# A graph network on one core: the node stage of the next quad runs between the table tiles of the present one

### Which function is being tuned?

```python
# end of the first layer, per node
agg = sums / jnp.maximum(cnt, 1.0)[:, None]
z = jnp.concatenate([x, agg], axis=1)
return jax.nn.relu(z @ W2a + b2a) @ W2b + b2b
...
# the second layer
for l in range(L):                                     # L = 3
    ht = jnp.einsum('nd,rdo->nro', h, W_rel[l])        # the table: 16 rows of messages per node
    h_rel = jax.ops.segment_sum(ht[src, etype], dst, num_segments=n) + h @ W_loop[l] + b_rel[l]
    z = (h @ W_gat[l]).reshape(n, H, DH)               # and attention heads
    el = jnp.sum(z * attn_l[l], axis=-1)
    er = jnp.sum(z * attn_r[l], axis=-1)
    ...                                                # softmax over the edges of a node
    hc = jnp.concatenate([h_rel, h_gat], axis=1) @ W_fuse + b_fuse
    if l == 0:
        gate = jax.nn.sigmoid(jnp.concatenate([hc, avg], axis=1) @ W_gate + b_gate)
        hc = hc * gate
    h = jax.nn.relu(hc)
```

### What was edited?

In the first layer the node stage of quad q+1 is cut into steps, and each engine runs these between the table tiles of quad q; the same is done in layers 1 and 2 with the node stage of the layer before. The features of a quad stay in SBUF (`H0`, `H1`, two buffers each) and go straight into the table's matmuls; they are still stored to `hT_d`, which the node stage loads one layer later. Node steps use PSUM banks 6 and 7. The gate is worked out only in the first layer, and in the others ScalarE applies the ReLU on the way out of PSUM. The last node stage runs one quad ahead of the normalisation A2, which takes the features from SBUF. Relation weights, attention weights and node weights have semaphores of their own and are loaded at different points. All engines but GpSimd have the three layers written out in place of a loop, with the quads of these stages written out too. The diff is cut; every new step begins with a return for q == NQ, which is not shown.

```diff
         AQ = [aq, carve([4, D])]
+        H0 = [tC, tD]
+        H1 = AQ
...
@@ SyncE @@
+            def f0_load(q):
+                load("F0", q % 2, XQ[q % 2], quad_of(x_pad, q))
+                load("F0", q % 2, HQ[q % 2], quad_of(h0_d, q))
+
+            def f0_sum(q):
+                if q < NQ:
+                    sp.wait_ge(F0d.sem, F0d.after(q, "stats"))
+                    store("F0", quad_of(x1_d, q), xo[:, :, :])
+
+            def f0_feature(q):
                 sp.wait_ge(F0a.sem, F0a.after(q, "h1T"))
...
+                store("F0", feature_quad(q), H0[q % 2][:, :, :])
+
+            def f1_load(l, q):
+                load("F1", q % 2, HT[q % 2], feature_quad(q))
+
+            def f1_feature(l, q):
+                if l == 0:
+                    sp.wait_ge(G1d.sem, G1d.after(q, "h"))
+                else:
+                    sp.wait_ge(F1a.sem, F1a.after(l * NQ + q, "h"))
+                store("F1", feature_quad(q), H1[q % 2][:, :, :])
...
+            def relations(l):
+                for k in range(2):
+                    sp.dma_start(wrel[:, k * (R // 2):(k + 1) * (R // 2), :],
+                                 a["L1_gnn_W_rel"][l, k * (R // 2):(k + 1) * (R // 2)].rearrange("r k f -> k r f")
+                                 ).then_inc(layer_ld, 16)
...
+            def table_store(l, q, t):
+                n = (l * NQ + q) * 4 + t
+                sp.wait_ge(T1td.sem, n * 2 + 4)
+                sp.wait_ge(T1ta.sem, n * 2 + 4)
+                sp.dma_start(tab_d[q * 512 * R:(q + 1) * 512 * R, :].rearrange(
+                    "(p t r) k -> p t (r k)", t=4, r=R)[:, t, :],
+                    tabq[t % 2][:, :, :].rearrange("p r k -> p (r k)")).then_inc(st_tab[t % 2], 16)
+
+            f0_load(0)
+            f0_load(1)
+            attention_weights(0)
+            node_weights(0)
+            sp.wait_ge(added, BODY + T)
+            relations(0)
+            f0_sum(0)
+            for q in range(NQ):
+                f0_feature(q)
+                if q + 2 < NQ:
+                    f0_load(q + 2)
+                er_store(0, q)
+                table_store(0, q, 0)
+                table_store(0, q, 1)
+                f0_sum(q + 1)
+                table_store(0, q, 2)
+                table_store(0, q, 3)
             stored("F0", 1)
             for u in range(2):
...
+            for l in range(LAYERS):
+                if l > 0:
+                    f1_load(l - 1, 0)
+                    f1_load(l - 1, 1)
+                    relations(l)
+                    f1_feature(l - 1, 0)
+                    for q in range(NQ):
+                        if q + 2 < NQ:
+                            f1_load(l - 1, q + 2)
+                        er_store(l, q)
+                        for t in range(3):
+                            table_store(l, q, t)
+                        if q + 1 < NQ:
+                            f1_feature(l - 1, q + 1)
+                        table_store(l, q, 3)
+                    stored("F1", l)
+                    node_weights(l)
...
@@ VectorE @@
...
+                    ins = v.scalar_tensor_tensor(yq[:, t, :], b1b_r[:, :], ind[:, t:t + 1], b4(6)[:, t, :],
                                                  ALU.mult, ALU.add)
                 ins.then_inc(F0d.sem, 1)
...
+            def f0_norm(q):
...
+                written(dve, "F0", q)
+                loaded(dve, "F0", q % 2, q // 2)
                 dve.wait_ge(F0p.sem, F0p.after(q, "o"))
...
+                c.link(dve, v.tensor_tensor(xo[:, :, :], b4(7), XQ[q % 2][:, :, :], ALU.add))
                 c.link(dve, v.tensor_tensor(xo[:, :, :], xo[:, :, :], row4(b2b_r), ALU.add))
                 layer_stats(c, xo).then_inc(F0d.sem, 1)
                 dve.wait_ge(F0a.sem, F0a.after(q, "sd"))
                 layer_scale(c, F0d.sem)
                 c.end()
...
+            def f1_gate(q):
...
+                written(dve, "F1", q)
+                dve.wait_ge(G1a.sem, G1a.after(q, "gate"))
+                v.scalar_tensor_tensor(H1[q % 2][:, :, :], tD[:, :, :], 0.0, tE[:, :, :], ALU.max, ALU.mult
+                                       ).then_inc(G1d.sem, 1)
...
+            def spread(l, q, t):
+                rnd = l * NQ + q
+                dve.wait_ge(st_tab[t % 2], (rnd * 2 + t // 2) * 16 + 16)
+                v.tensor_copy(tabq[t % 2][:, :, D:KT], zq[:, t, 0:FZ].unsqueeze(1).to_broadcast([P, R, FZ]))
...
+            def messages(l, q, t):
+                n = (l * NQ + q) * 4 + t
+                for j in (2, 3):
+                    dve.wait_ge(T1tp.sem, n * 4 + j + 1)
+                    v.tensor_copy(tabq[t % 2][:, 4 * j:4 * j + 4, 0:D], b4(j)).then_inc(T1td.sem, 1)
+
+            f0_mean(0)
+            attention_weights(0)
+            f0_agg(0)
+            f0_norm(0)
+            for q in range(NQ):
+                heads(0, q)
+                f0_mean(q + 1)
+                spread(0, q, 0)
+                messages(0, q, 0)
+                f0_agg(q + 1)
+                spread(0, q, 1)
+                messages(0, q, 1)
+                spread(0, q, 2)
+                f0_norm(q + 1)
+                messages(0, q, 2)
+                spread(0, q, 3)
+                messages(0, q, 3)
+
+            for l in range(LAYERS):
+                if l > 0:
+                    f1_mean(l - 1, 0)
+                    attention_weights(l)
+                    if l == 1:
+                        f1_gate(0)
+                    for q in range(NQ):
+                        heads(l, q)
+                        f1_mean(l - 1, q + 1)
+                        for t in range(3):
+                            spread(l, q, t)
+                            messages(l, q, t)
+                        spread(l, q, 3)
+                        if l == 1:
+                            f1_gate(q + 1)
+                        messages(l, q, 3)
...
+
+            def a2_norm(q):
...
+            f1_mean(LAYERS - 1, 0)
+            for q in range(NQ):
+                f1_mean(LAYERS - 1, q + 1)
+                a2_norm(q)
...
@@ ScalarE @@
+            def f0_hidden(q):
...
                 act.wait_ge(F0p.sem, F0p.after(q, "agT"))
...
+                s.copy(tA[:, :, :], b4(7)).then_inc(F0a.sem, 1)
                 act.wait_ge(F0p.sem, F0p.after(q, "u"))
...
+                s.activation(tE[:, :, :], b4(6), ACT.Relu, bias=b2a_c[:, 0:1]).then_inc(F0a.sem, 1)
+
+            def f0_norm(q):
...
                 act.wait_ge(F0d.sem, F0d.after(q, "stats"))
                 sqrt4(mv[:, :, 1], F0a.sem)
                 act.wait_ge(F0d.sem, F0d.after(q, "ln"))
                 normalise(xo, ho).then_inc(F0a.sem, 1)
+
+            def f0_feature(q):
...
                 act.wait_ge(F0p.sem, F0p.after(q, "h1T"))
...
+                s.copy(H0[q % 2][:, :, :], b4(6)).then_inc(F0a.sem, 1)
...
+            def f1_fused(l, q):
...
+                rnd = l * NQ + q
+                if l == 0:
+                    act.wait_ge(F1p.sem, F1p.after(rnd, "hc"))
+                    s.activation(tD[:, :, :], b4(6), ACT.Identity, bias=bfuse_c[:, 0:1]).then_inc(F1a.sem, 1)
+                else:
+                    if l < LAYERS - 1:
+                        written(act, "F1", rnd)
+                    act.wait_ge(F1p.sem, F1p.after(rnd, "hc"))
+                    s.activation(H1[q % 2][:, :, :], b4(2 if l == LAYERS - 1 else 6), ACT.Relu, bias=bfuse_c[:, 0:1]).then_inc(F1a.sem, 1)
+
+            def f1_gate(q):
...
+                act.wait_ge(G1p.sem, G1p.after(q, "gate"))
+                s.activation(tE[:, :, :], b4(7), ACT.Sigmoid, bias=gbias_c[:, 0:1]).then_inc(G1a.sem, 1)
...
+            f0_turned(0)
+            f0_hidden(0)
+            f0_norm(0)
+            f0_feature(0)
+            for q in range(NQ):
+                messages(0, q, 0)
+                f0_turned(q + 1)
+                messages(0, q, 1)
+                f0_hidden(q + 1)
+                messages(0, q, 2)
+                f0_norm(q + 1)
+                messages(0, q, 3)
+                f0_feature(q + 1)
+
+            for l in range(LAYERS):
+                if l > 0:
+                    f1_sides(l - 1, 0)
+                    f1_fused(l - 1, 0)
+                    if l == 1:
+                        f1_gate(0)
+                    for q in range(NQ):
+                        messages(l, q, 0)
+                        f1_sides(l - 1, q + 1)
+                        messages(l, q, 1)
+                        f1_fused(l - 1, q + 1)
+                        messages(l, q, 2)
+                        if l == 1:
+                            f1_gate(q + 1)
+                        messages(l, q, 3)
...
+
+            f1_sides(LAYERS - 1, 0)
+            f1_fused(LAYERS - 1, 0)
+            for q in range(NQ):
+                f1_sides(LAYERS - 1, q + 1)
+                f1_fused(LAYERS - 1, q + 1)
...
@@ TensorE @@
+            def f0_turn(q):
...
+                loaded(pe, "F0", q % 2, q // 2)
                 pe.wait_ge(F0d.sem, F0d.after(q, "sm"))
...
```

(203 more changed lines are left out.)

147 lines of the change are left out of this document (56 added, 91 removed).

### What did one profiled run look like?

One profiled execution on the slowest core, in us unless ns is written; L12 is line 12 of the kernel. 1 busy time (PEld: TensorE's weight loads), 2 busy tenths in 40 slices (PEclk: granted clock), 3 DMA queues, 4 the chain that ended last, 5 costly groups with the idle time before them and its releaser, 6 DMA issues.

```text
span 13573.4 us, 163493 instructions
## 1 busy us (share of the span) xinstructions
PE 7269.6 (54%) x31719; PEld 5474.1 (40%) x31719; DVE 6720.8 (50%) x21354; ACT 1435.4 (11%) x4017; POOL 7944.6 (59%) x8233
## 2 busy tenths in 40 slices
PE   0000664577567887788867888444434434443443
PEld 0000664466435664366533665233333333333332
DVE  7730664355346674466735676344343343334334
ACT  0010111122220002200021000300010000000000
POOL 0777677777206772077702776277537747774773
PEclk9999776677687777877878777555555555555555
DMA  2000343222276553955648555222232232223224
GB/s 109 1 15 16 122 142 120 70 80 79 58 289 213 176 177 91 361 174 175 181 135 313 172 178 150 75 52 53 50 99 53 52 92 53 52 52 93 52 53 111
DMA packets 675269, 1557.26 MB, mean 115 GB/s; under 512 B 300890, under 2 KB 337438, under 8 KB 645256
## 3 DMA queue, kind: packets, MB, share of 16 engines
q0 software_dynamic: 303392, 635.15, 19.0%
q1 hardware_dynamic: 356648, 837.76, 17.6%
q10 hardware_dynamic: 14976, 81.80, 1.6%
HBM read 1000.52 MB, written 556.74 MB: 115 GB/s over the span
## 4 chain that ended last, share of the span: by engine, by line
POOL 24%; issue 23%; PE 16%; DMA 15%; DVE 15%; ACT 3%; DVEq 2%; SPq 1%; POOLq 0%; ACTq 0%
POOL arena L830 16%; POOL rec_d L824 8%; PE psum L1908 5%; DMA tab_d<-arena 5%; DMA arena<-chtab_d,srcr 3%; PE psum L1884 3%; DVE arena L1262 3%; PE psum L1710 2%; DMA arena<-y_d,arena 1%; DMA arena<-h_d,srcr 1%; PE psum L1704 1%; PE psum L1790 1%; DMA rec_d<-arena 1%; DMA arena<-rec_d 1%; DVEq L1132 1%
## 5 line engine op out<-in xcount | busy, mean ns | idle before, releaser
L830 POOL DMA_INDIRECT arena<-tab_d,idxr x2496 | 2441.0, 978 | 2452.2 <-SPq L672 1641.9
L1790 PE MATMUL psum<-arena 128*128 128x129 f32 x8320 | 2077.1, 427 | 2509.5 <-DMA arena<-chtab_d,srcr 1875.2
L830 POOL DMA_INDIRECT arena<-chtab_d,srcr x2496 | 2357.2, 944 | 1277.0 <-issue 1271.8
L1790 PEld LDWEIGHTS psum<-arena 128*128 128x128 f32 x8320 | 1781.4, 316 | 2787.1 <-issue 2772.4
L1143 DVE TENSOR_TENSOR arena<-arena,psum 128x129 f32 x4160 | 1203.6, 289 | 2343.7 <-PE psum L1790 1896.1
L824 POOL DMA_INDIRECT rec_d<-arena x1568 | 1570.6, 1002 | 892.8 <-issue 490.6
L1884 PE MATMUL psum<-arena 128*128 128x260 f32 x4992 | 1856.0, 531 | 207.6 <-DVE arena L1262 198.1
L1884 PEld LDWEIGHTS psum<-arena 128*128 128x128 f32 x4992 | 1163.5, 256 | 622.1 <-DVE arena L1262 391.2
L1262 DVE TENSOR_TENSOR arena<-arena,psum 128x260 f32 x2496 | 1051.8, 421 | 288.3 <-PE psum L1884 24.1
L830 POOL DMA_INDIRECT arena<-h_d,srcr x832 | 786.4, 945 | 564.3 <-issue 562.1
L830 POOL DMA_INDIRECT arena<-y_d,arena x832 | 786.2, 945 | 263.9 <-issue 199.3
(11 more groups left out here) (281 smaller groups left out, 7934.0 us busy)
## 6 DMA issues: line engine op xcount, KB each, us to landing
tab_d<-arena SPq DMA_DIRECT2D x156, 2080.0 KB, 7.6
arena<-oh_d SPq DMA_DIRECT2D x156, 768.0 KB, 4.8
arena<-ohT_d SPq DMA_DIRECT2D x156, 512.0 KB, 5.5
oh_d<-arena ACTq DMA_DIRECT2D x52, 1024.0 KB
arena<-tab_d,idxr POOLq DMA_INDIRECT x2496
arena<-oh_d SPq DMA_DIRECT2D x156, 256.0 KB, 4.4
arena<-chtab_d,srcr POOLq DMA_INDIRECT x2496
arena<-rec_d SPq DMA_DIRECT2D x212, 132.0 KB
```

The lines of the kernel that those rows point to most:

```text
L830: nc.gpsimd.indirect_dma_start(out=dst, out_offset=None, in_=table, in_offset=bass.IndirectOffsetOnAxis(ap=at, axis=0)).then_inc(done, 16)
L1790: mm(bank[2 + t][:, 0:width], onehot[:, g, t, :], src[:, t, 0:width], start=True, stop=True).then_inc(summed, 1)
```

### What were the times without the change?

| what | value |
| --- | --- |
| time, median of 3 runs | 13584.61 us (13574.91 to 13585.87) |
| the profiled execution | 13575.19 us, its span 13573.4 us |
| busy: TensorE / VectorE / ScalarE / GpSimd | 54% / 50% / 11% / 59% |
| largest shares of the chain that ended last | GpSimd 24%, issue 23%, PE 16%, DMA 15%, DVE 15% |
| GpSimd idle ahead of table gathers, until the stores of a table had landed | 1641.9 us in 3 times |
| GpSimd idle between the last table gather and the first gather of the third graph layer | 311.02 us |

### What happened to the run time?

Faster: a run takes 4.2% less time than it did.

The changed kernel takes 13005.34 us (12996.31 to 13008.93, 4 runs) against 13583.43 us before in the same runs: 578 us less, ratio 0.9575, 95% interval 0.956 to 0.9589. The profiled execution has a span of 13002.5 us, before 13573.4 us.

The account below looks back on a forecast made before the run. The prediction took the store queue to bound the table stage, with the node chain standing before it. Gains of 168 (layer 0), 218 (layers 1 and 2) and 110 us (last stage) made 496 us: 13090 us, range 12960 to 13250.

Parts of the forecast that it names:

- The stores set the pace of the table stage: Table stage of each layer: the store queue sets the pace, DMA engines 0.99 busy at 399 GB/s.
- Layer 0, 168 us forecast: Node and table stage of layer 0: 425 us with 13 quads of 30 us, instead of 593; 168 us gained.
- the stall: Layer 0 table quad: in-order waits, above all VectorE holding tile 2 during ScalarE's square root, some 6 us.
- The first uncovered quad, the start and the last landing: Layer 0: 22 us for one node quad left uncovered, plus 13 us for the start and last landing.
- Layers 1 and 2, 109 us each forecast: Node stage of 160 us, less 12 for one quad at the start and 39 in 13 quads: 109 us gained, twice.
- TensorE being close to full, about 3 us in each of 13 quads: Layers 1 and 2: node steps lengthen each table quad by about 3 us, 39 us per layer.
- The last stage, 110 us forecast: After layer 2: 311 us without a gather, holding the last node stage and the normalisation, should shrink by about 110 us.
- Dropping the gate, and running the two side by side: After layer 2: no gate, and last node stage beside the normalisation, together gain about 110 us.
- The way to the other side: Table stages: small transfers queue behind 2 MB stores, quads take 42 us, 598 us more, 13690 us; chance of slower 0.03.

### Why was the prediction right, and where its terms were off?

The main cause of the 578 us is that the node stage now runs, step by step, in time that the table stores leave free. The three idle times of GpSimd ahead of the table gathers fell from 605, 518 and 520 us to 390, 369 and 368. With the same node steps behind the four table tiles of a quad instead of between them, and everything else as changed, the kernel took 13402.29 us instead of 13005.34: 397 us of the gain hang on this interleaving alone. With a wait for the quad's stores ahead of the node steps as well, it took 13692.58 us, more than before.

One smaller part no run separated: the changed kernel also loads the weights of a layer earlier. Before, TensorE stood still for them between node stage and table stage, 10.4, 14.8 and 13.5 us in the three layers (groups by line from 3520 to 4130, 5200 to 5730 and 6800 to 7340 us). After, TensorE's transpose of the attention weights, which had those waits, waited 0.5 us for a load in layer 0 and for none in the others, so up to 38 us of the 515 in these gaps may be due to it.

```profile
L1847 PE MATMUL psum<-ident,wgat 128*128 128x128 f32 x1 | 0.5, 475 | 10.4 <-DMA bgat_c<-in_L_gnn_b_gat 10.4
L1847 PE MATMUL psum<-ident,wgat 128*128 128x128 f32 x1 | 0.5, 473 | 14.8 <-DMA bgat_c<-in_L_gnn_b_gat 14.8
L1847 PE MATMUL psum<-ident,wgat 128*128 128x128 f32 x1 | 0.5, 477 | 13.5 <-DMA bgat_c<-in_L_gnn_b_gat 13.5
```

- **The stores set the pace of the table stage: right.** Before, the DMA engines were busy 0.99 of a table stage at 399 GB/s; after, 0.91 to 0.94 at 359 to 372 GB/s, with a node quad's work added to each table quad. The Trainium skill, page "DMA: Bandwidth & Descriptors", section Specifications, gives 435 GB/s as the ceiling of the fabric and about 358 GB/s as the limit of the memory for one core; the 399 GB/s measured here lie between the two, so the trace does not bear the lower one out as a limit.
- **Layer 0, 168 us forecast, 215 measured.** The term that was too large is the stall: 6 us a quad were put down for engines that hold a table tile while a node step waits, above all VectorE while ScalarE takes the square root. A quad took 26.2 us instead of the 30 forecast. It had been 21.6, and 2 us were forecast for more bytes, so the stall is about 2.6 us by this estimate. The wait for the square root is hardly in it, 4.4 us in 12 quads (the row below, from the groups by line of the changed kernel, 3577 to 3915 us). Two smaller terms were off as well. The first uncovered quad, the start and the last landing took 56 us where 22 + 13 were put down. And the time before was added up to 593 us, though the idle time measured was 604.5. The node matmuls also became shorter with the clock, which the forecast did not count: in the old node stage the granted clock was 0.55, and a node matmul of 512 columns took 1140 ns; among the table tiles it is 0.93, and the same matmul takes 601 ns. What that is worth in the 26.2 us was not measured. The Trainium skill, page "TensorE: Matmul & The Clock Gate", section "What's actually happening", says that the clock follows how busy TensorE has lately been; the trace agrees, with TensorE busy 148 of 290 us at 0.55 and 276 of 330 us at 0.93.

```profile
L1045 DVE RECIPROCAL rstd<-sd 128x4 f32<-128x4 f32 x12 | 2.1, 178 | 4.4 <-ACT sd L1615 4.4
```

- **Layers 1 and 2, 109 us each forecast, 149 and 152 measured.** The step that was off is "TensorE being close to full, about 3 us in each of 13 quads". TensorE was busy 278 of 310 us and yet not what a quad waited for: quads took 22.3 and 22.2 us where 21.6 had been the pace of the stores alone, 0.7 us more and not 3, which makes 30 us. Most of the rest lies ahead of the first table store: before, 183 us passed in layer 1 from the first load of the node stage to that store, where 160 were put down (the pause for the weights is in them), and after, 21 us, where 12 were.
- **The last stage, 110 us forecast, 66 measured: one half of the step failed.** "Dropping the gate, and running the two side by side" was to gain; dropping the gate did, running side by side did not. With the stages one behind the other and the gate in the first layer only, the last idle time was 226 us; the changed kernel, which also runs the last node stage beside the normalisation, has 245. The features for the quad after next are loaded behind the stores of the present one, and TensorE waits 77.6 us for them. With only these loads issued earlier the idle time was 169 us and the kernel took 12945.56 us. That is 57 us less than with the stages one behind the other, so running side by side, with the features handed over in SBUF, does pay once the loads are ahead.
- **The gate.** In the kernel before, with its layers written out, working out the gate in the first layer only brought the time to 13384.74 us, 200 us less. It would be wrong to add these to the gain of the overlap. In the changed kernel the idle time ahead of layer 1, whose node stage has the gate, is 369.18 us, and that ahead of layer 2, without it, 367.73: the two differ by 1.5 us, so among table tiles the gate costs next to nothing. In the last stage, which has no table stores to hide behind, the lighter gate took 86 us off with the stages one behind the other; in the changed order it was not measured by itself.
- **The way to the other side did not come.** It was that small transfers behind 2 MB stores would stretch a table quad to 42 us. They are issued up to two quads ahead, and in the three table stages after, the only transfer that ended an idle time of TensorE, VectorE or ScalarE is a table store (81.9 us on VectorE and 117.5 us on ScalarE in layer 0). A quad of 44 us was seen in another way: with the node steps behind the four tiles instead of between them the kernel took 13402.29 us, and layer 0 gained nothing.

The forecast total, 496 us, and the measured 578 differ by 82: 47 + 40 + 43 too little in the three table stages and 44 too much in the last make 86, and the other few us lie outside these gaps. The error of the last stage hid a third of the other three, which is luck.

### What carries over to other kernels?

A stage paced by stores has room on its engines for a neighbour's chain, but only if the chain is cut into steps that go between the tiles: the same steps put behind the tiles cost 397 us here. The store queue runs dry meanwhile (DMA share 0.52 in place of 0.91 in layer 0), and TensorE's granted clock falls (0.72 in place of 0.93). Work that is hidden in this way is worth next to nothing when it is removed (1.5 us for the gate of a layer), so price a lighter step (the gate) only in the stages that nothing covers. And in a stage that overlaps two others, look at the order in which one engine issues loads and stores: loads issued behind the stores of the same quad cost 60 us of the kernel's time.

### What had not been expected

- Undoing the overlap made the kernel slower than it had been before the change, 13692.58 against 13583.43 us: handing features over quad by quad splits the table stage into 13 starts when nothing fills the pauses and each quad's stores are waited for (DMA share 0.44, before 0.99).
- ScalarE's table loads follow the loops. Before, there were 13 a layer at the evictions of the table stage and two in each node quad of these layers; with the layers written out the first kind was gone, and in the changed kernel, with the quads written out too, four are left from 3300 to 8200 us. Each takes 1283 ns, and in the timeline of the kernel before, in a node quad of layer 0, the next activation follows at once. The Trainium skill, page "ScalarE: Activation LUTs", section "What ACT_TABLE_LOAD costs", has the same 1283 ns and about 1380 ns of drain on top, for every switch to a different set of functions; these rows show the load (start, us, engine, line) but no such pause after it:

```profile
5270.27 1.28 ACT L1654 ACT_TABLE_LOAD   x1
...
5270.31 1.13 PE L1940 MATMUL psum<-arena,wgate 128*128 128x512 f32 x2 [0.78 <-ACT arena L1652]
...
5271.57 0.69 ACT L1654 ACTIVATE arena<-psum,gbias_c 128x512 f32<-128x512 f32 x1
```

- What the table loads of the node stage cost by themselves was not measured: no run took them away with the stages one behind the other. The rows above let it be estimated. The activation needs the gate's matmul, which ended at about 5271.44 us, 0.1 us ahead of the load's end, so this load costs about 0.1 us of a quad's 12.3. The quad's other load ended 3.2 us ahead of the activation behind it (5273.55 and 5276.72 us), which waited for TensorE.
